# Cross-attention over 1500 context rows: two tiles per step in palindromic order, and a fourth score quarter in the second projection bank

## The chip, the cores and the metric

The kernel runs on one core of one Trainium2 chip. The core's engines work from queues of their own and meet at semaphores: TensorE (PE in the profile, with PEld its weight loads), VectorE (DVE), ScalarE (ACT), GpSimd (POOL) and SyncE (SP), which here only issues transfers. The metric is the device time of one execution in microseconds. The kernel before takes 1406.45 us, the median of 3 runs (1406.36 to 1406.49).

## What is computed

The reference adds two gated sublayers to `x` (32 images of 56 rows, 256 wide):

```python
def _L0_xattn_ref(x, context, Wq, Wk, Wv):            # context: 32 x 1500 x 256
    q = x @ Wq.T
    k_raw = context @ Wk.T
    v_raw = context @ Wv.T
    q = q.reshape(b, n, NHEADS, HEAD_DIM).transpose(0, 2, 1, 3)      # 32 heads of 8
    kv = jnp.concatenate([k_raw, v_raw], axis=-1)
    kv = kv.reshape(b, m, NHEADS, HEAD_DIM, 2)
    k = kv[..., 0].transpose(0, 2, 1, 3)
    v = kv[..., 1].transpose(0, 2, 1, 3)
    q = _rmsnorm(q)
    k = _rmsnorm(k)
    scores = jnp.einsum('bhnd,bhmd->bhnm', q, k) * HEAD_DIM ** (-0.5)
    attn = jax.nn.softmax(scores, axis=-1)
    out = jnp.einsum('bhnm,bhmd->bhnd', attn, v)
...
x = x + jnp.tanh(g_xattn[0]) * _L0_xattn_ref(_layernorm(x, axis=-1), ctx_2048, L0_xattn_Wq, L0_xattn_Wk, L0_xattn_Wv)
x = x + jnp.tanh(g_ffn[0]) * _L0_ffn_ref(_layernorm(x, axis=-1), L0_ffn_W_gate, L0_ffn_W_qkv)
```

The second sublayer is a small gated self-attention over the 56 rows of each image. The change leaves its arithmetic alone.

## The kernel before, in words

The 1500 context rows of an image are 12 tiles of 125 rows; 32 images make 384 tiles `T`. Every engine runs the same written-out loop over `T`, and works in one turn on tiles of different age: the context transposes are 9 tiles ahead of the scores (`AHEAD_T`), the projection 7 (`AHEAD_P`), the key normalisation 4 (`AHEAD_N`). What holds the engines together is semaphores alone; within an engine the written order is the order.

One turn for one tile is:

- SP loads the tile (`cx`, line 568).
- PE, `context_transpose` (line 966): two transposes into the bank XC. ACT copies them out rounded (`cth`, line 670), DVE subtracts to get the rest (`ctl`, line 852); the rounded part and the rest are multiplied in separate passes.
- PE, `project` (line 1023): six matmuls of 512 columns into the bank Y, keys in columns 0 to 255 and values in the rest. ACT copies the values out (`v9`, line 718) and squares the keys (`ksq`, line 721); DVE copies the keys out (`kc`, line 857), which frees Y, and sums the squares (`kms`, line 861).
- For two tiles together, the reciprocal roots: POOL adds an epsilon (line 614), ACT takes logarithm and exponential (lines 726 and 728), POOL makes one Newton step of five operations (lines 621 to 628).
- DVE normalises (`khat`, line 868) and splits into a high and a low half-precision part (`kp`, lines 877 and 882); POOL repeats both parts (line 635), and a transfer transposes them into `kt` (line 576).
- PE, `score` (line 1033): 32 small matmuls, in four row groups, into the four banks of S, a quarter of the heads in each. ACT takes the exponential in two halves of two banks (`prob`, line 734).
- PE, `weigh` of the tile before (line 1048): 12 matmuls that accumulate probabilities times values in PV, over the 12 tiles of an image. A column of ones in the values gives the softmax's denominator.

The eight banks are S (four), PV, Y, XC and XK. In the loop XK serves `select` (line 1063) alone: after every second image the accumulators, copied out by ACT (`pvs`, line 742), are turned into rows of heads there, and DVE divides and adds them to `x` (lines 886 to 903).

The order of PE within a turn is written so:

```python
for T in range(-AHEAD_T, NT + 2):
    if 0 < T + AHEAD_T < NT:
        context_transpose(T + AHEAD_T)
    if is_rows(T + AHEAD_P):
        project(T + AHEAD_P)
    if is_rows(T):
        ...
        score(T)
    if T > 2 * TILES and T % (2 * TILES) == 1:
        select(T // (2 * TILES) - 1)
    if is_rows(T - 1):
        weigh(T - 1)
```

## Time and profile before

| What | Value |
| --- | --- |
| Median of 3 runs | 1406.45 us |
| Profiled execution, its own time | 1406.97 us |
| Its span, first to last instruction | 1405.1 us |
| PE busy | 1333.2 us (95%) |
| ACT busy | 1167.1 us (83%) |
| DVE busy | 1035.3 us (74%) |
| POOL busy | 687.3 us (49%) |
| Mean granted TensorE clock | 0.986 |

Busy time is a sum over the whole span. The attention loop runs from about 97 to 1277 us and is even throughout, so one turn of it tells nearly all; before it stand weights and queries, after it the second sublayer. In a timeline the first number is the start of a group of like instructions, the second the time that the group keeps the engine busy, and a bracket at the end tells how long the engine stood idle before it and what released it. PE's instructions overlap: a matmul's row lasts until its result is written, while the next has long started. So on PE it is the distance of starts that counts.

### The profile page before, as it was taken

The numbers are of one execution on the slowest core, as the hardware profiler recorded it, in microseconds if no ns is written. First come the engines' busy times: TensorE is split into PE (matmuls) and PEld (weight loads), VectorE is DVE, ScalarE is ACT, GpSimd is POOL, SyncE is SP. The second block draws the span as 40 slices with busy tenths as digits, with TensorE's granted clock in tenths as the row PEclk, the third lists the DMA queues.
The fourth block names the chain that finished last, engine by engine and source line by source line (L and its number), as shares of the span: only waits on it lengthen the run. The fifth ranks groups of instructions, "written<-read, shape, count | busy, mean of one in ns | idle before, by whom it ended". The sixth has DMA issues, their size and how long they took to land.

```text
span 1405.1 us, 63700 instructions
## 1 busy us (share of the span) xinstructions
PE 1333.2 (95%) x26346; PEld 964.9 (69%) x26346; DVE 1035.3 (74%) x2783; ACT 1167.1 (83%) x2588; POOL 687.3 (49%) x1620
## 2 busy tenths in 40 slices
PE   3679999999999999999999999999999999987997
PEld 2547777777777777777777777777777777765775
DVE  7857777777777777777776777777777777773886
ACT  2749989898989898989898998989898989883554
POOL 2035555555555555555554555555555555552443
PEclk9999999999999999999999999999999999997998
DMA  6038777778778777777778877877788787761000
GB/s 128 5 73 135 133 127 131 126 131 126 135 126 132 125 134 127 131 126 135 127 132 133 124 135 126 133 128 131 127 132 124 133 127 133 129 105 20 15 18 25
DMA packets 462011, 159.49 MB, mean 114 GB/s; under 512 B 408331, under 2 KB 461723, under 8 KB 461726
## 3 DMA queue, kind: packets, MB, share of 16 engines
q1 hardware_dynamic: 461726, 155.42, 66.5%
q8 instruction: 212, 3.47, 1.1%
q14 instruction: 73, 0.60, 0.1%
HBM read 52.86 MB, written 1.84 MB: 39 GB/s over the span
## 4 chain that ended last, share of the span: by engine, by line
PE 84%; ACT 9%; issue 3%; DVE 2%; DMA 1%; SPq 1%; POOL 1%; POOLq 0%; DVEq 0%; ACTq 0%
PE Y L1023 35%; PE PV L1048 22%; PE XC L966 9%; PE S L1033 7%; ACT prob L734 5%; PE XK L1063 2%; PE Y L467 2%; ACT pvs L742 1%; ACT v L718 1%; PE PV L513 1%; PE S L487 1%; PE XK L463 1%; PE S L502 1%; PE S L992 1%; ACT ksq L721 1%
## 5 line engine op out<-in xcount | busy, mean ns | idle before, releaser
L734 ACT ACTIVATE prob<-S 125x896 f32<-125x896 f32 x768 | 666.6, 931 | 4.3 <-PE S L1033 4.3
L1048 PE MATMUL PV<-prob,v 125*27 125x168 f32 (+1 forms) x9216 | 372.5, 294 | 5.8 <-ACT pvs L742 4.6
L635 POOL COPY kp<-kp 128x512 f16<-128x512 f16 x384 | 234.7, 611 | 253.4 <-DVE kp L882 253.4
L857 DVE COPY kc<-Y 128x256 f32<-128x256 f32 x384 | 163.2, 425 | 260.3 <-ACT ksq L721 259.6
L1048 PEld LDWEIGHTS PV<-prob,v 125*27 125x27 f32 (+1 forms) x9216 | 248.5, 103 | 50.7 <-issue 6.8
L1023 PE MATMUL Y<-w_hi,cth 128*128 128x512 f32 x768 | 272.2, 435 | 7.1 <-DVE kc L857 7.0
L614 POOL TENSOR_TENSOR kme<-kms,c_eps 128x64 f32<-128x64 f32 x192 | 83.6, 436 | 328.2 <-DVE kms L861 328.2
L1023 PE MATMUL Y<-w_hi,ctl 128*128 128x512 f32 x768 | 242.4, 396 | 0.0
L1023 PE MATMUL Y<-w_lo,cth 128*128 128x512 f32 x768 | 241.3, 395 | 0.0
L718 ACT COPY v<-Y 128x256 f32<-128x256 f32 x384 | 144.0, 375 | 103.8 <-PE Y L1023 103.8
L1033 PEld LDWEIGHTS S<-q_t,kt 32*128 32x128 f16 x12288 | 105.8, 91 | 147.0 <-issue 147.0
L852 DVE TENSOR_TENSOR ctl<-XC,cth 128x256 fp32r<-128x256 f32 x384 | 162.1, 422 | 23.7 <-ACT cth L670 21.9
L868 DVE TENSOR_TENSOR khat<-kc,kr 128x256 f32<-128x256 f32 x384 | 175.4, 457 | 1.3 <-POOL kr L628 1.0
L966 PE MATMUL XC<-ident,cx 128*128 128x128 f32 x768 | 168.4, 301 | 6.9 <-ACT q_t L688 5.2
L882 DVE TENSOR_TENSOR kp<-khat,kp 128x256 f16<-128x256 f32 x384 | 164.4, 428 | 13.2
L670 ACT CAST cth<-XC 128x256 fp32r<-128x256 f32 x384 | 154.1, 401 | 20.7 <-PE XC L966 20.7
L1023 PEld LDWEIGHTS Y<-w_hi,ctl 128*128 128x128 f32 x768 | 143.9, 187 | 35.1
L1023 PEld LDWEIGHTS Y<-w_lo,cth 128*128 128x128 f32 x768 | 144.4, 188 | 33.0
L861 DVE TENSOR_REDUCE kms<-ksq 128x32 f32<-128x256 f32 x384 | 156.9, 409 | 0.0
L1033 PE MATMUL S<-q_t,kt 32*128 32x56 f16 x12288 | 148.8, 184 | 6.1 <-ACT prob L734 5.8
L721 ACT ACTIVATE ksq<-Y 128x256 f32<-128x256 f32 x384 | 150.1, 391 | 0.0
L966 PEld LDWEIGHTS XC<-ident,cx 128*128 128x128 f32 x768 | 77.8, 141 | 78.1 <-issue 71.8
(148 smaller groups left out, 1393.7 us busy)
## 6 DMA issues: line engine op xcount, KB each, us to landing
cx<-in_ctx_dram SPq DMA_DIRECT2D x384, 125.0 KB
kt<-kp SPq DMA_TRANSPOSE x384, 3.7
xs<-in_x_dram SPq DMA_DIRECT2D x4, 448.0 KB
out_dram<-xs SPq DMA_DIRECT2D x32, 56.0 KB
wn_qkv<-in_L_ffn_W_qkv_dram SPq DMA_DIRECT2D x1, 768.0 KB, 11.4
xs<-in_x_dram SPq DMA_DIRECT2D x4, 64.0 KB
wn_q<-in_L_xattn_Wq_dram SPq DMA_DIRECT2D x1, 256.0 KB, 7.8
wn_kv<-in_L_xattn_Wk_dram SPq DMA_DIRECT2D x1, 256.0 KB, 9.8
```

Of the source, the lines that this page charges most:

```text
L635: nc.gpsimd.tensor_copy(parts[:, :, 2:4], parts[:, :, 0:2]).then_inc(kp_done, 1)
L718: nc.scalar.copy(v9[:, T % VB, 0:H * VW].rearrange("p (h c) -> p h c", c=VW)[:, :, 0:DH], Y[:, 256:512].rearrange("p (h d) -> p h d", d=DH))
L721: nc.scalar.activation(ksq[:, T % 2], y_keys, ACT.Square, scale=DH ** -0.5).then_inc(sq_done, 1)
L734: nc.scalar.activation(dst, S[0:MT, 2 * half:2 * half + 2, 0:448], ACT.Exp, scale=DH ** -0.5).then_inc(done, 1)
L852: nc.vector.tensor_tensor(ctl[:, T % C_BUFS], x_ctx, cth[:, T % C_BUFS].bitcast(F32), ALU.subtract).then_inc(ctl_ready, 1)
L857: nc.vector.tensor_copy(kc[:, T % K_BUFS], Y[:, 0:256].rearrange("p (h d) -> p h d", d=DH)).then_inc(y_free, 1)
L868: nc.vector.tensor_tensor(khat[:], kc[:, T % K_BUFS], kr[:, T // 2 % R_BUFS, T % 2].rearrange("p (h o) -> p h o", o=1).broadcast_to((P, H, ...
L882: nc.vector.tensor_tensor(parts[:, :, 1], khat[:], parts[:, :, 0], ALU.subtract).then_inc(lo_done, 1)
L966: tail = nc.tensor.transpose(x_ctx[:, c], cx[:, T % CX_BUFS, c * P:c * P + P], ident[:])
L1023: tail = nc.tensor.matmul(Y[:], a[:, T % C_BUFS, c], w[:, c].rearrange("p e h d -> p (e h d)"), start=(n == 0), stop=(n == len(steps) - 1))
L1033: tail = nc.tensor.matmul(S[:, i, c * N:(c + 1) * N], kt[rows, T % KT_BUFS, c], q_t[rows, c, n // 2, HALF * (n % 2):HALF * (n % 2) + N], s ...
L1048: tail = nc.tensor.matmul(PV[32 * quad:32 * quad + heads * VW, at * N:(at + heads) * N], v9[0:MT, T % VB, h * VW:(h + heads) * VW], prob[0 ...
```

## The change

A step now takes two tiles, an even and an odd one. PE transposes both into XC (four transposes, one bank), projects the even tile into Y and the odd one into XK, computes the even tile's scores, weighs both tiles of the step before, and computes the odd tile's scores. ACT follows in the order: drain XK, exponential of the even tile, exponential of the odd tile, cast of the next context pair, drain Y, root estimate. The exponential of a tile is no longer in two halves but in three quarters and one. The fourth quarter of an even tile lies in S, that of an odd tile in XK, after its projection was drained. The even tile takes three quarters first, the odd tile the single one first.

DVE and POOL work on both tiles in one instruction (`ctl`, `kms`, `khat`, both parts of `kp`, the repeat), but for the two copies out of Y and XK. `select` writes to Y in place of XK, and one more DVE copy (`got`) takes its result out. The distances are in steps of two tiles: 5, 4 and 3. There are three buffers of `prob`; some buffers of the second sublayer are laid over others. The core of the diff:

```diff
-KT_BUFS, KP_BUFS, K_BUFS, C_BUFS, R_BUFS = 6, 3, 4, 3, 3
+KT_BUFS, KP_BUFS, K_BUFS, C_BUFS, R_BUFS, P_BUFS = 6, 2, 3, 2, 3, 3
+NU = NT // 2
-AHEAD_P, AHEAD_N, AHEAD_T = 7, 4, 9
+AHEAD_P, AHEAD_N, AHEAD_T = 4, 3, 5
+        x_pair = XC[:].rearrange("p (e c m) -> p e c m", e=2, c=IC)
+        kv_banks = (Y, XK)
+        def fourth(T):
+            return XK if T % 2 else S[:, 3]
...
-            for u in range(NT // 2 + 1):
-                if u < NT // 2:
+            for u in range(NU + 1):
+                if u < NU:
                     keys_eps(u)
                 if u > 0:
-                    keys_repeat(2 * u - 2)
-                if u < NT // 2:
+                    keys_repeat(u - 1)
+                if u < NU:
                     keys_rsqrt(u)
-                if u > 0:
-                    keys_repeat(2 * u - 1)
...
-            def exps(T, half, done):
+            def exps_main(T):
                 act.wait_ge(sc_done, T + 1)
-                dst = prob[0:MT, T % 2, half * 896:half * 896 + 896].rearrange("p (a n) -> p a n", a=2)
-                nc.scalar.activation(dst, S[0:MT, 2 * half:2 * half + 2, 0:448], ACT.Exp,
-                                     scale=DH ** -0.5).then_inc(done, 1)
+                dst = prob[0:MT, T % P_BUFS, 0:3 * CHUNKS_K * N].rearrange("p (a n) -> p a n", a=3)
+                nc.scalar.activation(dst, S[0:MT, 0:3, 0:CHUNKS_K * N], ACT.Exp, scale=DH ** -0.5
+                                     ).then_inc(exp_main, 1)
+            def exps_fourth(T):
+                act.wait_ge(sc_done, T + 1)
+                nc.scalar.activation(prob[0:MT, T % P_BUFS, 3 * CHUNKS_K * N:4 * CHUNKS_K * N],
+                                     fourth(T)[0:MT, 0:CHUNKS_K * N], ACT.Exp, scale=DH ** -0.5
+                                     ).then_inc(exp_fourth, 1)
...
+            for u in range(-AHEAD_T - 1, NU + 1):
+                if is_pair(u + AHEAD_P):
+                    drain_projection(u + AHEAD_P, 1)
+                if is_pair(u):
+                    exps_main(2 * u)
+                    exps_fourth(2 * u)
+                if u > 0 and 2 * u % TILES == 0:
+                    weighted_out(2 * u // TILES - 1)
+                if is_pair(u):
+                    exps_fourth(2 * u + 1)
+                    exps_main(2 * u + 1)
+                if 0 < u + 1 + AHEAD_T < NU:
+                    context_hi(u + 1 + AHEAD_T)
+                if is_pair(u + 1 + AHEAD_P):
+                    drain_projection(u + 1 + AHEAD_P, 0)
+                if is_pair(u + AHEAD_P):
+                    keys_estimate(u + AHEAD_P)
...
             def score(T):
+                pe.wait_ge(kt_ready[T % KT_BUFS], kt_count(T))
+                if T > 0:
+                    pe.wait_ge(exp_main, T)
+                if T > 1:
+                    pe.wait_ge(exp_fourth, T - 1)
+                if T % 2:
+                    pe.wait_ge(z_free, min(T // 2 + AHEAD_P + 1, NU))
...
+            for u in range(-AHEAD_T, NU + 1):
+                t = u // TILES - 1
+                if 0 < u + AHEAD_T < NU:
+                    context_transpose(u + AHEAD_T)
+                if t >= 0 and u % TILES == 1:
+                    pe.wait_ge(got_done, t + 1)
+                if is_pair(u + AHEAD_P):
+                    project(u + AHEAD_P, 0, y_free)
+                    if u > 0:
+                        pe.wait_ge(exp_fourth, 2 * u)
+                    project(u + AHEAD_P, 1, z_free)
+                if is_pair(u):
+                    score(2 * u)
+                if is_pair(u - 1):
+                    weigh(2 * u - 2)
+                    weigh(2 * u - 1)
+                if is_pair(u):
+                    score(2 * u + 1)
+                if t >= 0 and u % TILES == 0:
+                    select(t)
```

On PE, in the even part of the loop, one turn stood so (line, operation, out<-in by the program's names, shape, count):

```order
L966 MATMUL XC<-ident,cx 128x128 x2
L1023 MATMUL Y<-w_hi,cth 128x512 x2
L1023 MATMUL Y<-w_lo,cth 128x512 x2
L1023 MATMUL Y<-w_hi,ctl 128x512 x2
L1033 MATMUL S<-q_t,kt 128x56 x32
L1048 MATMUL PV<-prob,v 27x168 x8
L1048 MATMUL PV<-prob,v 18x112 x4
```

Now a step has, behind its four transposes and the first two matmuls into Y:

```order
L1067 MATMUL Y<-w_lo,cth 128x512 x2
L1067 MATMUL Y<-w_hi,ctl 128x512 x2
L1067 MATMUL XK<-w_hi,cth 128x512 x2
L1067 MATMUL XK<-w_lo,cth 128x512 x2
L1067 MATMUL XK<-w_hi,ctl 128x512 x2
L1085 MATMUL S<-q_t,kt 128x56 x32
L1100 MATMUL PV<-prob,v 27x168 x8
L1100 MATMUL PV<-prob,v 18x112 x4
L1100 MATMUL PV<-prob,v 27x168 x8
L1100 MATMUL PV<-prob,v 18x112 x4
L1085 MATMUL S<-q_t,kt 128x56 x3
L1085 MATMUL XK<-q_t,kt 128x56
```

The last two rows stand eight times: those are the odd tile's scores. Like work of the two tiles now follows each other, and the scores frame the weighing.

On ACT, in the same part, two turns stood so (a drain is the row `v` and the row `ksq`):

```order
L726 ACTIVATE kln<-kme 128x64
L728 ACTIVATE kr<-kln 128x64
L718 COPY v<-Y 128x32x8
L721 ACTIVATE ksq<-Y 128x256
L734 ACTIVATE prob<-S 125x896 x2
L670 CAST cth<-XC 128x256
L718 COPY v<-Y 128x32x8
L721 ACTIVATE ksq<-Y 128x256
L734 ACTIVATE prob<-S 125x896 x2
L670 CAST cth<-XC 128x256
```

Now one step:

```order
L738 ACTIVATE kln<-kme 128x64
L740 ACTIVATE kr<-kln 128x64
L728 COPY v<-XK 128x32x8
L733 ACTIVATE ksq<-XK 128x256
L746 ACTIVATE prob<-S 125x1344
L752 ACTIVATE prob<-S 125x448
L752 ACTIVATE prob<-XK 125x448
L746 ACTIVATE prob<-S 125x1344
L679 CAST cth<-XC 128x512
L728 COPY v<-Y 128x32x8
L733 ACTIVATE ksq<-Y 128x256
```

Four exponentials stand in a row between the drains of XK and Y, and one context cast takes the place of two.

On POOL, in the key chain, two tiles stood so:

```order
L614 TENSOR_TENSOR kme<-kms,c_eps 128x64
L635 COPY kp<-kp 128x32x16
L621 TENSOR_TENSOR kmh<-kme,c_half 128x64
L622 TENSOR_TENSOR kn<-kr 128x64
L624 TENSOR_TENSOR kn<-kn,kmh 128x64
L626 TENSOR_TENSOR kn<-kn,c_three 128x64
L628 TENSOR_TENSOR kr<-kn,kr 128x64
L635 COPY kp<-kp 128x32x16
```

Now:

```order
L625 TENSOR_TENSOR kme<-kms,c_eps 128x64
L646 COPY kp<-kp 128x64x16
L632 TENSOR_TENSOR kmh<-kme,c_half 128x64
L633 TENSOR_TENSOR kn<-kr 128x64
L635 TENSOR_TENSOR kn<-kn,kmh 128x64
L637 TENSOR_TENSOR kn<-kn,c_three 128x64
L639 TENSOR_TENSOR kr<-kn,kr 128x64
```

The repeat behind the Newton step is gone; the one ahead of it has both tiles.

## Rows read from the trace of the kernel before

**Rows 1.** Busy time by stretches, 100 to 700 us; columns stand in the row.
```profile
core 0: us, PE busy (x) PEld busy (x) DVE busy (x) ACT busy (x) POOL busy (x), PEclk, DMA share, GB/s
100.00:700.00 600.00, 595.83 (x12597) 430.98 (x12600) 445.24 (x1195) 539.94 (x1184) 319.42 (x780) 1.00 0.78 130
```
**Rows 2.** Timeline, PE, one tile: start, busy us, engine, line, operation, tiles, shapes, count.
```profile
703.22 0.44 PE L966 MATMUL XC<-ident,cx 128*128 128x128 f32 x2
...
703.96 0.63 PE L1023 MATMUL Y<-w_lo,cth 128*128 128x512 f32 x2
704.42 0.63 PE L1023 MATMUL Y<-w_hi,ctl 128*128 128x512 f32 x2
704.99 0.39 PE L1033 MATMUL S<-q_t,kt 32*128 32x56 f16 x32
705.30 0.96 PE L1048 MATMUL PV<-prob,v 125*27 125x168 f32 x24
706.20 0.44 PE L966 MATMUL XC<-ident,cx 128*128 128x128 f32 x2
```
**Rows 3.** Timeline, PE, 705.05 to 705.2 us: the last projection matmul alone.
```profile
704.66 0.40 PE L1023 MATMUL Y<-w_hi,ctl 128*128 128x512 f32 x1
```
**Rows 4.** Timeline, ACT, 703.1 to 709.3 us.
```profile
704.23 0.41 ACT L670 CAST cth<-XC 128x256 fp32r<-128x256 f32 x1
704.48 0.30 ACT L726 ACTIVATE kln<-kme 128x64 f32<-128x64 f32 x1
...
705.09 0.38 ACT L718 COPY v<-Y 128x256 f32<-128x256 f32 x1
705.36 0.39 ACT L721 ACTIVATE ksq<-Y 128x256 f32<-128x256 f32 x1
705.64 1.74 ACT L734 ACTIVATE prob<-S 125x896 f32<-125x896 f32 x2
707.23 0.40 ACT L670 CAST cth<-XC 128x256 fp32r<-128x256 f32 x1
```
**Rows 5.** Timeline, all engines, 1266 to 1274 us: last tiles, without projections.
```profile
1271.22 0.39 PE L1033 MATMUL S<-q_t,kt 32*128 32x56 f16 x32 [0.44 <-ACT prob L734]
...
1271.70 1.73 ACT L734 ACTIVATE prob<-S 125x896 f32<-125x896 f32 x2 [0.63 <-PE S L1033]
1273.57 0.39 PE L1033 MATMUL S<-q_t,kt 32*128 32x56 f16 x32 [1.07 <-ACT prob L734]
```
**Rows 6.** Costliest groups, page: count, busy and mean ns, idle before and releaser.
```profile
L1048 PE MATMUL PV<-prob,v 125*27 125x168 f32 (+1 forms) x9216 | 372.5, 294 | 5.8 <-ACT pvs L742 4.6
```
**Rows 7.** Timeline, PE, 688.9 to 695.8 us: the turn with a select.
```profile
689.11 0.44 PE L966 MATMUL XC<-ident,cx 128*128 128x128 f32 x2
...
691.46 1.98 PE L1063 MATMUL XK<-ident,pvs 128*128 128x36 f32 x16 [0.19 <-ACT pvs L742]
...
694.26 0.44 PE L966 MATMUL XC<-ident,cx 128*128 128x128 f32 x2
```
**Rows 8.** Timeline, PE, two other places with transposes of the same shape in a row.
```profile
58.40 0.61 PE L982 MATMUL S<-ident,xn 128*128 128x128 f32 x4
...
1309.68 1.04 PE L502 MATMUL S<-ident,pr 128*128 128x128 f32 x8
```
**Rows 9.** Timeline, DVE and POOL, key chain; last, one line's durations: minimum/median/maximum ns.
```profile
703.45 0.42 DVE L868 TENSOR_TENSOR khat<-kc,kr 128x256 f32<-128x256 f32 x1
...
704.72 0.61 POOL L635 COPY kp<-kp 128x512 f16<-128x512 f16 x1 [0.68 <-DVE kp L882]
705.30 0.50 POOL L621 TENSOR_TENSOR kmh<-kme,c_half 128x64 f32<-128x64 f32 x1
...
707.13 0.32 POOL L628 TENSOR_TENSOR kr<-kn,kr 128x64 f32<-128x64 f32 x1
...
L868 DVE TENSOR_TENSOR khat<-kc,kr x292: 414/417/521, 301.2 to 1199.1; 128x256 f32<-128x256 f32 x146
```
**Rows 10.** Timeline, PE, start of the loop: second transposes, first scores.
```profile
71.79 0.66 PE L966 MATMUL XC<-ident,cx 128*128 128x128 f32 x2 [2.73 <-ACT q_t L688]
...
97.19 0.39 PE L1033 MATMUL S<-q_t,kt 32*128 32x56 f16 x32
```

More of the change, by code:

```diff
@@ L667, in _, with context_hi @@
             norm_estimate(act, 0)
[L668 to L670 removed]
+            def context_hi(u):
+                act.wait_ge(t1_done, u + 1)
+                nc.scalar.copy(cth[:, u % C_BUFS], x_pair).then_inc(cth_ready, 1)
             def step(c, C):
@@ new lines, in _, with keys_hi, keys_lo @@
+            hat = khat[:].rearrange("p e h d -> p (e h) d")
+            def keys_hi(u):
+                dve.wait_ge(khat_done, u + 1)
+                if u >= KP_BUFS:
+                    for T in (2 * (u - KP_BUFS), 2 * (u - KP_BUFS) + 1):
+                        dve.wait_ge(kt_ready[T % KT_BUFS], kt_count(T))
+                parts = kp[:, u % KP_BUFS].rearrange("p e h a d -> p (e h) a d")
+                nc.vector.tensor_copy(parts[:, :, 0], hat).then_inc(hi_done, 1)
+            def keys_lo(u):
+                parts = kp[:, u % KP_BUFS].rearrange("p e h a d -> p (e h) a d")
+                dve.wait_ge(hi_done, u + 1)
+                nc.vector.tensor_tensor(parts[:, :, 1], hat, parts[:, :, 0], ALU.subtract).then_inc(lo_done, 1)
@@ L908, in _ @@
             dve.wait_ge(s_tanh, 1)
-            for T in range(-AHEAD_T, NT + 2):
-                t, late = T // (2 * TILES) - 1, T % (2 * TILES)
-                if is_rows(T + AHEAD_P):
-                    keys_out(T + AHEAD_P)
-                    keys_ms(T + AHEAD_P)
-                if is_rows(T + AHEAD_N):
-                    keys_norm(T + AHEAD_N)
-                    keys_hi(T + AHEAD_N)
-                    keys_lo(T + AHEAD_N)
-                if 0 < T + 1 + AHEAD_T < NT:
-                    context_lo(T + 1 + AHEAD_T)
+            for u in range(-AHEAD_T - 1, NU + 1):
+                t, late = u // TILES - 1, u % TILES
+                if is_pair(u + AHEAD_P):
+                    keys_out(u + AHEAD_P, 1, z_free)
+                if 0 <= t < PAIRS - 1 and late == 0:
+                    end_got(t)
+                if is_pair(u + AHEAD_P):
+                    keys_ms(u + AHEAD_P)
+                if is_pair(u + AHEAD_N):
+                    keys_norm(u + AHEAD_N)
+                    keys_hi(u + AHEAD_N)
+                    keys_lo(u + AHEAD_N)
+                if 0 < u + 1 + AHEAD_T < NU:
+                    context_lo(u + 1 + AHEAD_T)
+                if is_pair(u + 1 + AHEAD_P):
+                    keys_out(u + 1 + AHEAD_P, 0, y_free)
                 if 0 <= t < PAIRS - 1:
+                    if late == 0:
+                        end_reciprocal(t)
+                    if late == 1:
+                        end_weighted(t)
                     if late == 2:
-                        end_reciprocal(t)
+                        end_add(t)
                     if late == 3:
-                        end_weighted(t)
-                    if late == 4:
-                        end_add(t)
-                    if late == 5:
                         end_stats(t)
@@ L960, in _, with context_transpose @@
             transpose_weights((XK, PV), wn_kv[:].rearrange("p w r i -> p (w r) i")).then_inc(wt_kv, 1)
-            def context_transpose(T):
-                pe.wait_ge(ctx_loaded[T % CX_BUFS], 16 * (T // CX_BUFS + 1))
-                if T > 0:
-                    pe.wait_ge(ctl_ready, T)
-                for c in range(IC):
-                    tail = nc.tensor.transpose(x_ctx[:, c], cx[:, T % CX_BUFS, c * P:c * P + P], ident[:])
+            def context_transpose(u):
+                if u > 0:
+                    pe.wait_ge(ctl_ready, u)
+                for e in range(2):
+                    T = 2 * u + e
+                    pe.wait_ge(ctx_loaded[T % CX_BUFS], 16 * (T // CX_BUFS + 1))
+                    for c in range(IC):
+                        tail = nc.tensor.transpose(x_pair[:, e, c], cx[:, T % CX_BUFS, c * P:c * P + P], ident[:])
                 tail.then_inc(t1_done, 1)
@@ L1032, in score @@
                         rows = slice(32 * i, 32 * i + 32)
-                        tail = nc.tensor.matmul(S[:, i, c * N:(c + 1) * N], kt[rows, T % KT_BUFS, c],
+                        tail = nc.tensor.matmul((S[:, i] if i < 3 else fourth(T))[:, c * N:(c + 1) * N], kt[rows, T % KT_BUFS, c],
                                                 q_t[rows, c, n // 2, HALF * (n % 2):HALF * (n % 2) + N],
@@ L1070, in _ @@
             pe.wait_ge(pv_init, 1)
-            for T in range(-AHEAD_T, NT + 2):
-                if 0 < T + AHEAD_T < NT:
-                    context_transpose(T + AHEAD_T)
-                if is_rows(T + AHEAD_P):
-                    project(T + AHEAD_P)
-                if is_rows(T):
-                    pe.wait_ge(kt_ready[T % KT_BUFS], kt_count(T))
-                    if T > 0:
-                        pe.wait_ge(expa_done, T)
-                        pe.wait_ge(expb_done, T)
-                    score(T)
-                if T > 2 * TILES and T % (2 * TILES) == 1:
-                    select(T // (2 * TILES) - 1)
-                if is_rows(T - 1):
-                    weigh(T - 1)
+            for u in range(-AHEAD_T, NU + 1):
[4 more added lines that the diff above has]
+                    pe.wait_ge(got_done, t + 1)
+                if is_pair(u + AHEAD_P):
+                    project(u + AHEAD_P, 0, y_free)
+                    if u > 0:
+                        pe.wait_ge(exp_fourth, 2 * u)
[9 more added lines that the diff above has]
+                    select(t)
             ffn_tensor(pe)
```

188 lines of the change are left out of this document (90 added, 98 removed).

## The prediction

> **What bounds the kernel now.** I read the busy time by stretches first. From 100 to 700 us TensorE (PE) is busy 595.83 of 600 us, ScalarE (ACT) 539.94, VectorE (DVE) 445.24, GpSimd (POOL) 319.42; the granted clock is 1.00 and the DMA engines are 78% busy [rows 1]. The reader should see that only PE is full, with ACT 10% behind it, so a reordering can win only on PE and must not make ACT wait more than that.
>
> Then PE's timeline of one tile: transposes of the next context tile at 703.22, projection into Y up to a last matmul at 704.66, scores at 704.99, weighing at 705.30, next transposes at 706.20 [rows 2, 3]. One tile is 2.98 us, two are 5.96. Inside the projection two matmuls start every 0.46 us (0.23 each), but from its last matmul to the first score it is 0.33: the change of work costs 0.10. Such a seam stands three times in a tile (projection to scores, scores to weighing, weighing to transposes).
>
> ACT's timeline gives its steps as starts: context cast to the next instruction 0.25, the two rsqrt steps 0.61 together (704.48 to 705.09), value copy and square 0.55 together (705.09 to 705.64), two exponentials 1.59 (705.64 to 707.23) [rows 4]. Last, the stretch without projections shows the loop from score to exponential and back: score to exponential 0.48, both exponentials 1.73, from their end to the next score 0.14 [rows 5].
>
> **The change part by part.** 384 steps become 192 steps of two tiles. On PE a step is now four transposes, twelve projection matmuls (Y, then XK), even scores, two weighings, odd scores. No matmul is added or dropped. What counts is the longest of the loops that a step closes.
>
> *The mixed loop (PE and ACT).* The odd scores overwrite banks that the even tile's large exponential reads, so they wait for it, and it stands on ACT behind the drain of XK. I add one turn:
> - One tile takes 1.44 us from its first transpose to its last projection matmul [rows 2, 3]. Two more transposes: eight in a row last 1.04, four 0.61, so 0.11 each, 0.22 [rows 8]. Six more projection matmuls at 0.23: 1.38 [rows 2]. Sum 3.04.
> - Last projection matmul to the value copy, 704.66 to 705.09: 0.43 [rows 3, 4]. Copy and square: 0.55.
> - The exponential of 1344 elements has no row. One of 896 lasts 1.74 - 0.795 = 0.945, a square of 256 0.39 [rows 4]: 0.87 ns per element, so 0.945 + 0.39 = 1.33. Bounds: 1.19 (one and a half pitches of 0.795) and 1.50 (three banks cost another fixed part, 0.39 - 0.22 = 0.17).
> - Back to PE: 0.14 [rows 5].
> - Odd scores to the next transposes has no row either. Scores to weighing is 0.31 (704.99 to 705.30) [rows 2]; I take that, since what is left behind is the same, with 0.41 (another 0.10 seam) as the upper end and 0.20 as the lower.
>
> Sum 3.04 + 0.43 + 0.55 + 1.33 + 0.14 + 0.31 = **5.80** us.
>
> *PE alone.* 3.04, then 0.33 to the scores, 0.31 to the weighing, 0.90 for the first weighing (705.30 to 706.20 [rows 2]), 0.80 for the second behind it (the 0.10 seam falls between equal work), 0.31: 5.69. The two steps merged thus save 5.96 - 5.69 = 0.27 on PE, and the mixed loop gives 0.11 of it back as a wait before the odd scores.
>
> *ACT loop.* From odd scores to the next: 0.48, the fourth quarter 0.40, three quarters 1.19 (0.795 per two quarters), the context cast of 512 0.47 (0.25 and 256 elements more), drain of Y 0.55, rsqrt 0.61, drain of XK 0.55, exponential 1.33, 0.14: 5.72. Splitting the exponential 3 + 1 costs nothing by these rows (same elements, same two instructions). ACT therefore has only 0.08 us of slack per step.
>
> *DVE and POOL.* Five DVE operations of 256 columns become one of 512 for two tiles, so DVE, at 74%, loses fixed costs. The reciprocal-root chain is the one to watch. On POOL the five small operations take 705.30 to 707.45, 2.15 us; then DVE's normalising, high and low part, 1.27 for one tile (703.45 to the repeat at 704.72); then POOL's repeat, 0.61 [rows 9]. Before, only one of the two repeats stood in front of the next root; now the whole of both does. For two tiles: 2.15 + about 2.0 (1.27 and 256 elements more in three operations, at most 0.27 each) + 1.2 (0.61 doubled) = 5.4, below 5.80: hidden, with 0.4 to spare. The normalising lasts 414 ns at least and 521 at most, so neighbours on POOL cost up to 0.11 [rows 9], too little to use up the 0.4.
>
> The Trainium skill, page "SBUF — State Buffer", section "Who interferes with whom", says more: DVE with two SBUF inputs and GpSimd reading SBUF take a shared port as an exclusive lock, and the second fully blocks. By that rule a POOL operation may stand for a whole 512-column DVE operation; the 521 ns row agrees in direction, not in size. What that would do here is the third rival, priced there from rows.
>
> *XK shared.* The odd scores also wait until DVE has copied XK's keys out. Squares end 0.27 + 0.39 after the copy began, the DVE copy (0.42, the median of the normalising, which has its size [rows 9]) and the way to PE follow: about 1.3, against 0.55 + 1.33 + 0.14 = 2.0 for the exponential. It is hidden by 0.7.
>
> *Image ends.* Every second image has the select. Before, its tile takes 694.26 - 689.11 = 5.15, so 2.17 extra, and the accumulator's copy holds PE 4.6 us in 16 images, 0.29 each [rows 6, 7]. Now that copy stands on ACT behind the even quarter (about 0.4 late for the select), the select itself takes 1.9 (2.80 to the next transposes less 0.90 of weighing), and the projection into Y waits for its copy out of Y, some 0.3: 2.6. The wait for the accumulator in the other image goes. 15 x (2.6 - 2.46) = +2.
>
> *Both ends.* Four last pairs without projection: 0.48 + 1.33 + 0.14 and 0.48 + 0.40 + 1.33 + 0.14 = 4.30 against 2 x 2.35 [rows 5], -1.6. The start fills 25.4 us now (71.79 to 97.19 [rows 10]) with eight tiles projected at the pace of the bank's drain; a second bank should take 1 to 3 off, I take 2. The extra copy of the last select lies on the path: +0.5. DMAs: as many, in pairs; a key transpose has two steps until its scores, 11 us, so none is waited for.
>
> Sum: 188 steps x (5.96 - 5.80) = -30.1, +2, -1.6, -2, +0.5: -31. The profiled execution took 1406.97 (span 1405.1), 0.5 above the median of the runs, 1406.45; so **1375**.
>
> **The rivals.** *PE sets the pace.* If one of the two terms without a row is at its lower end (odd scores to transposes 0.20, or the exponential 1.19), the mixed loop falls to 5.69 or 5.66, and ACT's or PE's loop decides, near 5.70: 188 x 0.10, 19 us less, 1356. For it: PE is 99% busy now. Against: the values taken are the ones whose rows are nearest. That both are at their ends (5.6 and less, below 1340) I leave out.
>
> *Dearer handovers.* Both upper ends (three banks in one instruction 1.50, seam 0.41) lift the mixed loop by 0.27; half of that, 5.93, gives 188 x 0.13, 24 more, 1399; at 5.96 nothing is left but the ends, 1405. Nothing in the rows speaks for it but that these two steps have none of their own.
>
> *The POOL and DVE loop, slower than before.* Roots, normalising and the doubled repeat form a loop of 5.4. If POOL is stopped once per step for a whole DVE operation of 512 columns (0.42 and 256 more elements at 0.27, 0.69), it is 6.1 and decides; it decides from 5.80 on, and costs more than today from about 6.0. 188 x 0.14 more than before, less 1 for the ends: about 1432. For it: before, the second repeat stood behind the root, outside this loop. Against: the longest row shows 0.11, not 0.69. This is the case that the rule of "SBUF — State Buffer" in the Trainium skill (above) would bring about if it held for the whole instruction.
>
> **How the numbers follow.** This kernel's measurement cannot tell less than 0.2% (2.8 us) from no change. Forecast 0.60; PE's pace 0.13; dearer handovers 0.14, of which 0.04 end within 0.2%; POOL and DVE 0.13. So faster 0.83, same 0.04, slower 0.13. The range reaches from the second case (1356, less a little for a quicker start) to the third's upper part: 1352 to 1403; what lies outside is the slower rival and the tails. The forecast's own range, with one of its unknown terms off by 0.05, is 1365 to 1386.
>
> **What would show it.** A step near 5.80 us from transposes to transposes; before the odd scores PE idle for about 0.1, released by the large exponential; ACT near 93% in the steady stretch, with its short waits at the odd scores and the XK drain; the repeat near 1.2 us and DVE's normalising not waiting long for the root; no wait of PE for DVE's copy of XK. Wrong would be a steady step of 5.95 or more, normalising that waits for POOL on every step with the lateness passed on to PE, an exponential of 1344 elements well over 1.35, or score to transposes over 0.4.

## The result, and the profile after

The changed kernel takes **1385.48 us** (median of 4 runs, 1382.90 to 1386.90) against 1406.47 (1406.36 to 1408.07) for the kernel before: ratio 0.9846, 95% interval 0.9828 to 0.9864. The forecast was 1375, range 1352 to 1403: faster, as predicted, but with two thirds of the gain. The profiled execution took 1384.36 us, span 1382.3, mean granted clock 0.981 (before 0.986).

Busy time of the same stretch as in [rows 1], columns as there:

```profile
100.00:700.00 600.00, 595.04 (x12803) 462.71 (x12802) 403.02 (x735) 545.90 (x1107) 305.36 (x694) 0.99 0.78 133
```

PE is as full as before and issues 12803 matmuls in place of 12597: 1.6% more work in the same time. DVE is 42 us lighter, as larger instructions promised. New is the granted clock, 0.99 in place of 1.00.

PE's timeline of one step, which answers to [rows 2, 3]:

```profile
703.06 0.28 PE L1100 MATMUL PV<-prob,v 125*18 125x112 f32 x4
703.35 0.20 PE L1085 MATMUL S<-q_t,kt 32*128 32x56 f16 x3
...
703.66 0.66 PE L1009 MATMUL XC<-ident,cx 128*128 128x128 f32 x4
704.08 0.74 PE L1067 MATMUL Y<-w_hi,cth 128*128 128x512 f32 x2
...
706.52 0.62 PE L1067 MATMUL XK<-w_hi,ctl 128*128 128x512 f32 x2
707.08 0.39 PE L1085 MATMUL S<-q_t,kt 32*128 32x56 f16 x32
707.40 1.73 PE L1100 MATMUL PV<-prob,v 125*27 125x168 f32 x48
709.13 0.20 PE L1085 MATMUL S<-q_t,kt 32*128 32x56 f16 x3
...
709.44 0.66 PE L1009 MATMUL XC<-ident,cx 128*128 128x128 f32 x4
```

From transposes to transposes it is 5.78 us; the mean of the 136 undisturbed steps of 188, from even score to even score, is 5.757 (forecast 5.80, before 5.96; 5.767 without the last two, 5.57 and 4.71, which have less work). ACT, which answers to [rows 4]:

```profile
701.40 0.37 ACT L728 COPY v<-XK 128x256 f32<-128x256 f32 x1
701.67 0.39 ACT L733 ACTIVATE ksq<-XK 128x256 f32<-128x256 f32 x1
701.95 1.30 ACT L746 ACTIVATE prob<-S 125x1344 f32<-125x1344 f32 x1
703.12 0.57 ACT L752 ACTIVATE prob<-S 125x448 f32<-125x448 f32 x1
703.83 0.55 ACT L752 ACTIVATE prob<-XK 125x448 f32<-125x448 f32 x1
704.27 1.29 ACT L746 ACTIVATE prob<-S 125x1344 f32<-125x1344 f32 x1
```

The large exponential ends at 701.95 + 1.30 = 703.25 and the odd scores start at 703.35: the mixed loop, seen. Three things that the forecast did not have stand beside it.

*Short breaks in the odd scores.* Timeline of PE, a step near 787 us:

```profile
786.83 0.20 PE L1085 MATMUL XK<-q_t,kt 32*128 32x56 f16 x1
786.85 0.20 PE L1085 MATMUL S<-q_t,kt 32*128 32x56 f16 x3
787.07 0.20 PE L1085 MATMUL XK<-q_t,kt 32*128 32x56 f16 x1
787.07 0.20 PE L1085 MATMUL S<-q_t,kt 32*128 32x56 f16 x3
```

Four scores otherwise start within 0.025 us; here 0.22 passes with no semaphore to wait for. There are 36 such breaks, nearly all of 0.12 to 0.25 us, in groups of steps in a row that begin every 120 to 150 us, and 37 steps are longer for them (or for what follows), 7.3 us in all.

*A lower clock behind some selects.* PE's timeline, then the busy time of a stretch inside it:

```profile
967.49 1.97 PE L1114 MATMUL Y<-ident,pvs 128*128 128x36 f32 x16 [0.43 <-ACT pvs L761]
969.30 0.64 PE L1009 MATMUL XC<-ident,cx 128*128 128x128 f32 x4
970.02 1.20 PE L1067 MATMUL Y<-w_hi,cth 128*128 128x512 f32 x2
971.02 1.05 PE L1067 MATMUL Y<-w_lo,cth 128*128 128x512 f32 x2
```
```profile
970.10:973.50 3.40, 3.40 (x8) 2.71 (x9) 2.77 (x5) 0.99 (x3) 1.74 (x2) 0.50 0.10 33
```

The granted clock is 0.50 here, the lower of its two levels (1.2 GHz), and a pair of projection matmuls takes 0.86 to 1.00 from start to start in place of 0.47. It falls so behind 5 of 15 selects (near 243, 533, 680, 970 and 1188 us); those steps take 9.66 to 9.94 us, the other ten 8.37 or 8.38. Ahead of each select PE stands idle for ACT's copy `pvs`, behind its transposes for DVE's copy `got`.

*A slow tail.* Last tiles, without projections, PE; this answers to [rows 5]:

```profile
1240.20 0.19 PE L1085 MATMUL S<-q_t,kt 32*128 32x56 f16 x3
1241.79 0.18 PE L1085 MATMUL XK<-q_t,kt 32*128 32x56 f16 x1 [1.39 <-issue]
1243.83 0.56 PE L1085 MATMUL S<-q_t,kt 32*128 32x56 f16 x32 [1.86 <-ACT prob L746]
```

One of the odd scores comes 1.6 us late, released by nothing that the profile knows ("issue"), and the exponential behind it is late by as much. The other slow steps of the tail have no such gap: in them the two weighings last 2.79 to 3.19 us in place of 1.73, at the lower clock.

Where the time went, from the starts of the first and the 377th tile's scores and of the second sublayer's transposes in both traces (forecasts from the prediction; spans, us):

| Part | Forecast | Measured |
| --- | --- | --- |
| Start, up to the first scores | -2 | -1.4 (97.2 to 95.8) |
| 188 steps, undisturbed | -30.1 | -38.9 (5.96 to 5.757 each, 38.2; two longer steps of the kernel before, 0.7) |
| Selects | +2 | +8.5, of it 7.4 by the clock |
| Breaks in the odd scores | 0 | +7.3 |
| Last four pairs and last select | -1.1 | +3.2 (23.9 to 27.1) |
| Second sublayer | 0 | -1.5 |
| Sum | -31 | -22.8 |

### The profile page after: what moved, and what is told of

Same layout as the page of the kernel before. It is cut to its first block, busy times and chain, and to the rows that moved or that the text cites. A ratio compares the mean times of both kernels' runs of the same rounds, so it can differ in the third digit from the quotient of the medians.

```text
span 1382.3 us, 61809 instructions
## 1 busy us (share of the span) xinstructions
PE 1310.3 (95%) x26346; PEld 1012.1 (73%) x26346; DVE 933.2 (68%) x1839; ACT 1158.9 (84%) x2396; POOL 644.9 (47%) x1428
## 4 chain that ended last, share of the span: by engine, by line
PE 88%; ACT 4%; issue 3%; DVE 2%; POOL 1%; DMA 1%; SPq 1%; POOLq 0%; DVEq 0%
PE PV L1100 21%; PE Y L1067 20%; PE XK L1067 19%; PE S L1085 9%; PE XC L1009 7%; PE Y L1114 2%; ACT prob L746 2%; PE Y L474 2%; PE PV L520 1%; PE S L1035 1%; PE S L494 1%; PE XK L470 1%; PE S L509 1%; DMA wn_kv<-in_L_xattn_Wv_dram 1%; ACT prob L752 1%
## 5 line engine op out<-in xcount | busy, mean ns | idle before, releaser
L746 ACT ACTIVATE prob<-S 125x1344 f32<-125x1344 f32 x384 | 498.5, 1298 | 2.2 <-PE S L1085 2.2
L646 POOL COPY kp<-kp 128x1024 f16<-128x1024 f16 x192 | 199.0, 1036 | 301.0 <-DVE kp L911 299.9
L876 DVE TENSOR_TENSOR ctl<-XC,cth 128x512 fp32r<-128x512 f32 x192 | 132.6, 691 | 153.1 <-ACT cth L679 153.1
L893 DVE TENSOR_TENSOR khat<-kc,kr 128x512 f32<-128x512 f32 x192 | 149.2, 777 | 31.2 <-POOL kr L639 20.2
L1067 PE MATMUL Y<-w_hi,cth 128*128 128x512 f32 x384 | 140.8, 449 | 1.1
L911 DVE TENSOR_TENSOR kp<-khat,kp 128x512 f16<-128x512 f32 x192 | 133.0, 693 | 6.6
L885 DVE TENSOR_REDUCE kms<-ksq 128x64 f32<-128x512 f32 x192 | 129.7, 675 | 0.0
L1067 PE MATMUL XK<-w_hi,cth 128*128 128x512 f32 x384 | 122.5, 400 | 0.0
L1067 PE MATMUL XK<-w_lo,cth 128*128 128x512 f32 x384 | 121.4, 397 | 0.0
L1067 PE MATMUL XK<-w_hi,ctl 128*128 128x512 f32 x384 | 120.7, 395 | 0.0
```

What stands on the lines that cost most here:

```text
L646: nc.gpsimd.tensor_copy(parts[:, :, 2:4], parts[:, :, 0:2]).then_inc(kp_done, 1)
L746: nc.scalar.activation(dst, S[0:MT, 0:3, 0:CHUNKS_K * N], ACT.Exp, scale=DH ** -0.5).then_inc(exp_main, 1)
L876: nc.vector.tensor_tensor(ctl[:, u % C_BUFS], x_pair, cth[:, u % C_BUFS].bitcast(F32), ALU.subtract).then_inc(ctl_ready, 1)
L885: nc.vector.tensor_reduce(kms[:, u % R_BUFS].rearrange("p e h -> p (e h)"), ksq[:].rearrange("p e h d -> p (e h) d"), AX.X, ALU.add).then_ ...
L893: nc.vector.tensor_tensor(khat[:].rearrange("p e h d -> p (e h) d"), kc[:, u % K_BUFS].rearrange("p e h d -> p (e h) d"), kr[:, u % R_BUFS ...
L911: nc.vector.tensor_tensor(parts[:, :, 1], hat, parts[:, :, 0], ALU.subtract).then_inc(lo_done, 1)
```

## The experiments

Each edits the changed kernel, or the experiment that is named. "Clean step" is the mean of undisturbed steps, as above.

**1 and 2. Which loop sets the step?** The values of one tile of each pair are copied by DVE, behind the keys, in place of ACT; first the odd tile's (out of XK, inside the mixed loop), then, with the two numbers exchanged, the even tile's (out of Y, outside it).

```diff
-                nc.scalar.copy(v9[...], bank[:, 256:512]...)
+                if e == 0:
+                    nc.scalar.copy(v9[...], bank[:, 256:512]...)
...
-                nc.vector.tensor_copy(kc[...], kv_banks[e][:, 0:256]...).then_inc(free, 1)
+                tail = nc.vector.tensor_copy(kc[...], kv_banks[e][:, 0:256]...)
+                if e == 1:
+                    tail = nc.vector.tensor_copy(v9[...], kv_banks[e][:, 256:512]...)
+                tail.then_inc(free, 1)
```

> The odd tile's values are copied out of XK by VectorE, behind the keys' copy, in place of ScalarE. If the mixed loop (drain of XK, large exponential, odd scores) sets the undisturbed step, the loop loses one copy of 0.27 us and the step goes from 5.76 us to what TensorE alone needs, 5.69 to 5.71: 10 to 13 us less, near 1373. If TensorE alone sets it already, the step stays at 5.76 and the time within 3 us of the change. The short breaks inside the odd scores (0.12 to 0.25 us, 36 of them): if they come from a sequencer that has no lead behind the wait for the exponential, they go with that wait; if they come from the supply of instructions, which is fetched in pieces of 256, some 30 to 40 of them stay.

> The even tile's values are copied out of Y by VectorE in place of ScalarE. That copy stands on ScalarE behind the exponentials and outside the mixed loop, but inside ScalarE's own loop. If the mixed loop sets the step, it stays at 5.76 us (time within 3 us of the change, ScalarE only waits longer for XK's projection). If ScalarE's own loop sets it, the step falls to 5.69 as in the sister run, 10 to 13 us less.

Odd: 1368.17 us (1365.58 to 1372.15), ratio 0.9725 (0.9697 to 0.9753); clean step 5.694, as expected; the time is 17 us below the change's, more than the 10 to 13 expected. Even: 1390.45 (1389.46 to 1393.83), ratio 0.9886 (0.9857 to 0.9916); clean step 5.771; the time misses the 3 us expected. ACT was relieved of the same copy both times, so ACT's own loop does not set the step; the mixed loop does. Once it is shortened the step stops at PE's own work, transposes to transposes in the first experiment:

```profile
705.95 0.66 PE L1014 MATMUL XC<-ident,cx 128*128 128x128 f32 x4
...
711.63 0.33 PE L1014 MATMUL XC<-ident,cx 128*128 128x128 f32 x1
```

5.68 us there, 5.694 on the mean, where the prediction had worked out 5.69 for PE alone. The breaks stayed (28 and 46), so it is not the wait ahead of the odd scores that makes them. In the second, ten more breaks (2.3 us) and 0.014 on each clean step (2) make most of the 5 us lost.

**3. The select behind the transposes.** `select(t)` moves from the end of a step to behind the next step's four transposes (the last one stays).

```diff
                 if t >= 0 and u % TILES == 1:
+                    select(t)
                     pe.wait_ge(got_done, t + 1)
...
-                if t >= 0 and u % TILES == 0:
+                if t == PAIRS - 1 and u % TILES == 0:
                     select(t)
```

> The select stands behind the next step's four transposes, so that they cover a part of its wait for the accumulators' copy. The step with a select took 8.38 us, 2.62 more than the others, in 10 of 15 cases, and about 9.8 in 5, where the granted clock fell to half behind it. If TensorE's idle time there costs, the step falls by about 0.4 us, to 8.0 (15 x 0.4 = 6 us), and some of the 5 falls of the clock go, 1.4 us each: 6 to 12 us less in all. If the accumulators' copy and the copy out of Y would have been waited for anyway, 0 to 2 us less.

1387.42 us (1380.93 to 1388.86), ratio 0.985 (0.9818 to 0.9882); selects 8.38 in 11 steps, 9.92 or 9.93 in 4. Nothing gained. The transposes now fill the wait ahead of the select (last odd score to select 0.11 in place of 0.61 us from start to start), but no longer the one behind it (last select matmul to the next projection 0.83). The chain is sums, `pvs`, select, `got`, projection; four transposes cover one of its two gaps, whichever.

**4. The banks undone.** The odd tile's fourth quarter goes back into S, and the odd scores wait for the even tile's fourth exponential too.

```diff
-            return XK if T % 2 else S[:, 3]
+            return S[:, 3]
...
-                if T > 1:
-                    pe.wait_ge(exp_fourth, T - 1)
+                if T > 0:
+                    pe.wait_ge(exp_fourth, T)
```

> The odd tile's fourth quarter goes into the same bank of S as the even tile's, so the odd scores wait for both exponentials of the even tile. If the odd scores' wait for ScalarE sets the step, it grows by the quarter's distance, 0.40 us, to 6.16: 188 x 0.4 = 75 us more, near 1460, slower than the kernel before. If TensorE sets the step and the wait is hidden behind the two weighings, it grows by less than 0.1: under 1405.

1500.97 us (one run), clean step 6.359: dearer by 0.60, not 0.40 to 0.44. PE's and ACT's timelines:

```profile
514.74 0.54 PE L1085 MATMUL S<-q_t,kt 32*128 32x56 f16 x32 [0.60 <-ACT prob L752]
716.50 0.39 PE L1085 MATMUL S<-q_t,kt 32*128 32x56 f16 x32 [0.60 <-ACT prob L752]
```
```profile
715.68 0.56 ACT L752 ACTIVATE prob<-S 125x448 f32<-125x448 f32 x1
```

In the step of the last two rows the exponential ends at 716.24 and the scores come 0.26 later, where it was 0.10 with the large one in the change. The missing 0.16 lies in this handover; why it is dearer wasn't tried further. The second bank is worth some 115 us: without it the change would be slower than before. The breaks stayed: the first row is an odd block that takes 0.54 in place of 0.39 because of one, and 46 steps have one of 0.06 us or more, though 0.60 us of idle time stands ahead of the odd block.

**5. The order undone.** Even scores, one weighing, odd scores, the other weighing.

```diff
                     weigh(2 * u - 2)
-                    weigh(2 * u - 1)
                 if is_pair(u):
                     score(2 * u + 1)
+                if is_pair(u - 1):
+                    weigh(2 * u - 1)
```

> The change with its order within the step alone undone: even scores, one weighing, odd scores, the other weighing (the banks and the exponentials' order stay as changed). If the second weighing is what covers the even tile's large exponential, as the prediction has it, the odd scores still start 2.05 us after the even ones (the exponential sets that), TensorE stands idle for some 0.85 us ahead of them, and the weighing that was moved (0.85 us) is paid behind them: 3.71 + 0.85 = 4.56, step 6.6 us, time near 1385 + 188 x 0.85 = 1545 us. Rival: the order within the step only brings fewer seams between kinds of matmuls, and ScalarE catches up elsewhere: step 5.75 to 5.85, time 1385 to 1405. On the short breaks inside the odd scores: if they are TensorE running ahead of its instruction supply in 224 quick instructions in a row, the idle time ahead of the odd scores lets the supply catch up, and the odd scores have no breaks (0 to 5, against 36).

1546.77 us (one run), clean step 6.635, one break in all. PE's timeline:

```profile
703.46 0.20 PE L1085 MATMUL S<-q_t,kt 32*128 32x56 f16 x3 [0.77 <-ACT prob L746]
...
703.78 0.96 PE L1100 MATMUL PV<-prob,v 125*27 125x168 f32 x24
```

The odd scores still start 2.05 us behind the even ones, now after 0.77 of idle time, and the weighing is paid behind them. Both forecasts (6.6 us, 1545) hold: the second weighing as cover of the exponential is what the order brings, not fewer seams. That the breaks go was expected too. The tail, in this order, takes 4.19 to 4.42 a step: the prediction's 4.30.

**6. The breaks.** 64 more transposes, 128 instructions with their weight loads, on PE ahead of the loop.

```diff
+            for _ in range(64):
+                nc.tensor.transpose(S[:, 0, 0:P], ident[:], ident[:])
             for u in range(-AHEAD_T, NU + 1):
```

> The change with 64 more transposes of the identity (128 instructions with their weight loads) on TensorE ahead of the loop, into a score bank that nobody reads; nothing else. Theory of instruction supply: breaks fall where the border of a 256-instruction piece comes inside the odd scores; a step has 264 instructions and a select step some 35 more, so the border moves by 8 + 35/12 = 10.9 a step, and 128 instructions more bring each group of breaks 128/10.9 = 11.7 steps, some 70 us, earlier: groups that began at 199, 345, 483, 635, 787, 908, 1060 us begin near 129, 275, 413, 565, 717, 838, 990, and 1136 us (up to 6 us later, as the start is longer). As many breaks as before within 10, clean step 5.76 us, time 1384 to 1393. Rival: something that repeats with the program's own data or with the memory (buffers, loads, refresh) makes the breaks: the groups stay at 199, 345, 483 us and so on, moved by no more than the start is.

1393.57 us (one run, 0.6 above the range expected), clean step 5.754, 38 breaks; the first scores come at 102.1 in place of 95.8. First break of each group, us (a single one of the change at 1137 is left out):

```
the change   199  345  483  635  787  908  1060  1206
forecast     129  275  413  565  717  838   990  1136
measured     116  279  414  556  720  849     -  1145
```

All groups but one stand within 13 us of the forecast (a group of two near 497 and the missing one near 990 were not forecast), and none stayed. One of them, PE's timeline, where the change has none:

```profile
279.45 0.31 PE L1085 MATMUL S<-q_t,kt 32*128 32x56 f16 x3
279.59 0.20 PE L1085 MATMUL XK<-q_t,kt 32*128 32x56 f16 x1
```

So the place of a break is set by the count of PE's instructions. A count in the traces says it more sharply. The trace has two matmuls for each of the program's 12 in a weighing, so a step has 128 matmuls, as many weight loads and 8 semaphore instructions: 264. Numbered in this way, all breaks of the change and all 38 of this run stand at one place of 256 (number 192 or 193), and within a group each break comes four scores, 8 instructions, earlier than in the step before (but for the last in the loop, at 1230 us).

Not every border costs. In the change's loop 62 of them lie within the odd scores. At 37 the next score is 0.11 to 0.36 us late, and there the last instruction transfer (the profile's queue q8) began 2.2 to 2.9 us before the border; at the other 25 it began 3.5 us or more before. In the fifth experiment 47 borders lie there, the transfer began 4.9 us or more ahead of all but one (3.0), and none costs. So it is the supply of instructions. Idle time ahead of the odd scores is not what ends the breaks, as the fourth experiment has it too; the fifth also leaves only one weighing in the row ahead of them. Why its transfers begin earlier was not tried.

**7. The clock behind the select.** The first experiment's kernel, with the four transposes behind a select given twice (the second four write the same numbers).

```diff
-                    for c in range(IC):
+                    for c in [*range(IC)] * times:
...
-                    context_transpose(u + AHEAD_T)
+                    context_transpose(u + AHEAD_T, 2 if t >= 0 and u % TILES == 1 else 1)
```

> The first experiment (odd tile's values copied by VectorE, 1368.2 us) with the four transposes of the step after a select given twice, which fills the 0.36 us in which TensorE there waits for VectorE's copy of the selected rows; the second four write the same numbers again. Theory that the idle time is what lets the granted clock fall to half behind a select: the falls behind a select (5 of 16) go or become rare, every select step comes at 8.2 to 8.3 us, time 1368.2 - 5 x 1.5 = 1360 to 1362 us. Rival, that the thin matmuls of the select themselves do it (or the window's place by chance): falls as many as before (4 to 6), select steps 8.2 and 9.8, time 1367 to 1370. A loss is looked for where the later transposes delay the projections: step behind a select over 8.4.

1359.24 us (1355.15 to 1361.49), ratio 0.9645 (0.9619 to 0.9672). No fall of the clock in the loop but one near 100 us; all 15 selects in the loop take 8.31. PE's timeline:

```profile
1023.89 1.98 PE L1119 MATMUL Y<-ident,pvs 128*128 128x36 f32 x16 [0.33 <-ACT pvs L762]
1025.70 1.07 PE L1014 MATMUL XC<-ident,cx 128*128 128x128 f32 x8
1026.53 0.71 PE L1072 MATMUL Y<-w_hi,cth 128*128 128x512 f32 x2
```

Work that computes nothing new, placed where PE waited, saves some 9 us.

**8. The tail.** The seventh, with the order of the fifth in the steps that have no projections left.

```diff
                     weigh(2 * u - 2)
-                    weigh(2 * u - 1)
+                    if is_pair(u + AHEAD_P):
+                        weigh(2 * u - 1)
                 if is_pair(u):
                     score(2 * u + 1)
+                if is_pair(u - 1) and not is_pair(u + AHEAD_P):
+                    weigh(2 * u - 1)
```

> The seventh experiment's kernel (1359.2 us) with the order within the step undone in the steps that have no projections left (the last four and the one behind them), and there alone: even scores, one weighing, odd scores, the other weighing. Theory that the tail of the change is slow because its quick instructions in a row outrun their supply and the stalls let the granted clock fall: with idle time of the exponential ahead of the odd scores and the weighing behind them the tail steps come at 4.2 to 4.4 us, as they did where the whole order was undone, instead of 4.3 to 6.1; from the even scores of the fourth step before the end to the feed-forward's first transposes 21 us instead of 25.4, time 1359.2 - 4.4 = near 1355 us. Rival, that the tail is set by ScalarE's exponentials (3.7 to 3.9 us a step) and the order does nothing there, or makes PE pay the second weighing: tail as long as before or up to 0.85 us a step longer, time 1359 to 1363.

**1355.83 us** (1355.69 to 1359.04), ratio 0.9649 (0.9630 to 0.9667): the best version, clearly ahead of both kernels. Its lead over the seventh does not show in the ratios, which overlap; in the trace the tail takes 21.1 us in place of 25.4, steps 4.19 to 4.39, as forecast. Busy time of the two tails, the seventh's and then this one's:

```profile
1210.30:1235.70 25.40, 17.72 (x513) 13.19 (x513) 3.81 (x23) 14.97 (x21) 4.58 (x8) 0.73 0.29 48
```
```profile
1208.40:1229.50 21.10, 17.22 (x512) 12.16 (x512) 3.73 (x23) 15.01 (x21) 4.35 (x8) 0.84 0.49 64
```

The work is the same; the clock rises from 0.73 to 0.84. The time came as forecast, but the theory on record did not hold: the seventh's tail has no break at a border that could go. One of its slow steps, ACT and PE:

```profile
1218.47 1.28 ACT L747 ACTIVATE prob<-S 125x1344 f32<-125x1344 f32 x1
```
```profile
1219.86 0.56 PE L1090 MATMUL S<-q_t,kt 32*128 32x56 f16 x32 [1.88 <-issue]
1220.35 3.21 PE L1105 MATMUL PV<-prob,v 125*27 125x168 f32 x48
```

The 1.88 us carry the mark "issue", but the scores start 0.11 after the large exponential ends (1219.75), as where it is named the releaser. Behind them both weighings run at the lower clock, 3.21 in place of 1.73, and the odd scores and their exponentials wait for them. In the new order only one weighing stands there, PE's waits ahead of the scores behind the first are 1.03 at most, and the steps stay at 4.2 to 4.4. How much of the gain is the clock and how much the order was not separated.

**9 and 10. The same filling in the change itself.** Nine has the seventh's edit alone. Ten adds the same four transposes ahead of the select, without a signal that they are done.

```diff
                 if t >= 0 and u % TILES == 0:
+                    if u + 1 + AHEAD_T < NU:
+                        context_transpose(u + 1 + AHEAD_T, tell=False)
                     select(t)
```

> The change itself with the four transposes behind a select given twice, and nothing else. If the idle time behind a select lets the clock fall there whatever sets the step: the five falls behind a select go, every select step 8.4 to 8.5 us, and the time is 1385.5 less five times 1.5 = 1377 to 1380 us. If the falls there hung on the first experiment's timing: falls stay (4 to 6) and the time 1384 to 1387.

> The change with both idle times of a select step filled: the next step's four transposes given once ahead of the select (TensorE waits 0.61 us from the last odd score to the select's first matmul, for ScalarE's copy of the sums) and twice behind it (the 0.36 us for VectorE's copy); the first eight write what the last four write, and only these tell of it. Behind the ninth experiment, which filled the second alone and kept its falls: if the idle time ahead of the select is what kept them, they go (0 to 1 of 15), every select step 8.4 to 8.6 us, time 1385.5 - 7.8 = 1376 to 1380 us. Rival: idle time around the select has nothing to do with it, the values copied by VectorE (the idle time of 0.07 us in every step that this takes away) made the difference in the seventh: falls 4 to 6 as before, time 1384 to 1388.

Nine missed: 1385.53 us (1382.51 to 1386.51), ratio 0.9847 (0.9826 to 0.9869), five falls as before. Ten hit: 1378.03 (1375.34 to 1380.67), ratio 0.9783 (0.9755 to 0.9811), no fall in the loop, every select 8.47 to 8.61. Busy time from 100 to 700 us, nine and then ten, and ten's PE timeline at a select:

```profile
100.00:700.00 600.00, 596.12 (x12842) 466.18 (x12840) 407.67 (x737) 547.49 (x1111) 293.53 (x695) 0.99 0.77 133
```
```profile
100.00:700.00 600.00, 599.59 (x12990) 469.39 (x12989) 409.05 (x740) 550.14 (x1114) 297.78 (x701) 1.00 0.77 134
```
```profile
1033.79 0.66 PE L1009 MATMUL XC<-ident,cx 128*128 128x128 f32 x4
1034.29 1.98 PE L1115 MATMUL Y<-ident,pvs 128*128 128x36 f32 x16
1036.10 1.07 PE L1009 MATMUL XC<-ident,cx 128*128 128x128 f32 x8
```

No idle time is left in brackets, and the clock is 1.00. In the change the wait ahead of the select had to go as well; in the first experiment's kernel, where PE no longer waits in every step and waits less ahead of the select (last odd score to select 0.52, not 0.61), filling one gap was enough; which of these differences makes that was not tried.

## Why the prediction was right, and where its sum was off

**The mixed loop.** Right, by the first and second experiments, and term by term. Transposes to last projection matmul 3.09 (706.52 and one pitch of 0.23, from 703.66; forecast 3.04), to the value copy 0.43 (0.43), copy and square 0.55 (0.55), exponential 1.30 (1.33), to the odd scores 0.10 (0.14), to the transposes 0.31 (0.31). Sum 5.78, forecast 5.80: one term 0.05 too short and two together 0.07 too long, which nearly cancel. The two terms without a row came out within 0.03 of the value taken, so "dearer handovers" and "PE sets the pace" fall; the latter is what the first experiment makes true.

**The covers.** The keys' copy out of XK ends at 702.52, 0.73 ahead of the exponential's end (forecast 0.7). The repeat takes 1.04 (1.2). DVE's and POOL's timelines of two steps, and one line's durations as minimum, median and maximum:

```profile
702.10 0.42 DVE L881 COPY kc<-XK 128x256 f32<-128x256 f32 x1 [0.43 <-ACT ksq L733]
...
703.22 0.84 DVE L893 TENSOR_TENSOR khat<-kc,kr 128x512 f32<-128x512 f32 x1
...
708.98 0.69 DVE L893 TENSOR_TENSOR khat<-kc,kr 128x512 f32<-128x512 f32 x1
```
```profile
703.19 0.32 POOL L625 TENSOR_TENSOR kme<-kms,c_eps 128x64 f32<-128x64 f32 x1
...
705.31 1.04 POOL L646 COPY kp<-kp 128x1024 f16<-128x1024 f16 x1 [1.80 <-DVE kp L911]
707.17 0.32 POOL L632 TENSOR_TENSOR kmh<-kme,c_half 128x64 f32<-128x64 f32 x1 [0.83 <-ACT kr L740]
...
708.97 0.87 POOL L625 TENSOR_TENSOR kme<-kms,c_eps 128x64 f32<-128x64 f32 x1
```
```profile
L625 POOL TENSOR_TENSOR kme<-kms,c_eps x148: 315/319/876, 301.5 to 1194.5; 128x64 f32<-128x64 f32 x148
```

POOL's wait of 1.80 for DVE is the loop's own normalising and splitting; its slack is the 0.83 that POOL then waits for ACT's root estimate. So the third rival falls, but the stop that it names does happen. Of 164 `kme` between 200 and 1200 us, 113 start ahead of `khat`; they take 0.32, and the `khat` behind them 0.79 to 0.86. The other 51 start behind it or within 0.005 us of it (708.97); there `khat` takes 0.68 or 0.69, and `kme` 0.70 to 0.88, to 0.17 or 0.18 after `khat` ends. Such a stop, up to 0.56 against the 0.69 priced, falls into the time in which POOL waits for DVE in any case, and so costs nothing here. The rule of the Trainium skill's page "SBUF — State Buffer", section "Who interferes with whom", is that the shared port is an exclusive lock and that the order of issue decides who is held up. This trace agrees: whichever of the two starts second is the longer one. The prediction looked at DVE's durations alone and so saw only 0.11 of it.

**"Image ends": mis-sized.** The select's 2.6 was measured as 2.62 (8.38 - 5.76), but the sum took the clock as granted in full, as in [rows 1]. Five falls made +8.5 of +2. That the idle time around the select is what lets the clock fall, the tenth experiment showed.

**"Both ends": wrong.** "4.30 each" for the last pairs is what the loop from score to exponential allows, and what the fifth and eighth experiments measured; in the change the steps took 4.7 to 5.9, the one of 5.88 by the stall of 1.39, those of 5.72 and 5.53 where both weighings ran at the lower clock ahead of the odd scores. The start was near (-1.4 for -2).

**"No matmul is added or dropped": too little.** The order puts the quick instructions of both tiles (two score blocks and two weighings) in one row, and the slow projections in another. In a fifth of the steps the border between two fetched pieces of instructions then falls inside the odd scores and costs time: +7.3, a term that the sum lacked.

So the step was better than forecast by 8.8 us, and three terms that have to do with how PE is fed and clocked (6.5 at the selects, 7.3 in the breaks, 4.3 in the tail) took 18 back.

## What to carry to other kernels

A reordering that merges like work pays when it puts cover under a wait; find the loop that closes through two engines, add it up term by term, and shorten a member of that loop only, as the first and second experiments show with the same copy. When PE is the bound, look at the granted clock around each short wait: redundant work in the gap can be worth more than removing the gap. Long rows of tiny matmuls can outrun the instruction supply; here idle time ahead of the last of them did not help (fourth experiment), and moving a weighing behind it did (fifth).

## What was not expected of the hardware

**Instruction supply.** The profile's queue table counts the instruction transfers of the changed kernel:

```profile
q8 instruction: 212, 3.47, 1.0%
```

That is 16.4 KB each. The Trainium skill, page "Runtime: NRT & Kernel Launch", section "Instruction fetch mechanics", has an engine fetch blocks of 16 KiB, 256 instructions, while it runs the one before, the crossing mostly hidden. The size agrees, and so does the one place of 256 at which all breaks stand (sixth experiment). "Hidden" holds for the clean steps only: a break costs 0.11 to 0.36 us in the loop's broken steps. The tail's stall of 1.39 us stands at the same place of 256; the idle times of 1.88 us and the like there carry the same mark, but are waits for an exponential.

**The clock.** With PE busy 99% of a stretch, 0.43 us of idle time ahead of 16 thin matmuls and 0.36 behind were enough, in a third of the places, to bring the granted clock to half for 3.4 us, 1.5 us lost each time; why in these five places and not in the other ten was not tried. Short idle time alone does not do it: in the fifth experiment PE stands idle for 0.77 us in each step, and in the loop its clock falls behind eight of the selects and nowhere else.
